# The join of a macaron block's first FFN and its attention: bias rows, layer-norm scales, combines and one weight load moved

### What does this kernel compute?

```python
x = x + 0.5 * ffn(layernorm(x))      # 16 experts of 512, top 2, and a shared expert of 2048
x = x + attention(layernorm(x))      # linear attention, 16 heads of 64
x = x + 0.5 * ffn(layernorm(x))      # the same weights
# attention: K = elu(h @ Wk.T + bk) + 1;  V = h @ Wv.T + bv;  KV = sum over tokens of K^T V
#            Q = elu(h @ Wq.T + bq) + 1;  out = (Q KV) / (Q . sum K) @ Wo.T + bo
```

### What was edited?

The bias rows of K and V move from the space of the shared weights into a result buffer (y2) that is free once its last scatter is done, so they are set and asked for before the last down product; only the ones column of V still waits for that. The pair buffers of the first FFN go from six to four, which leaves the place of Wq free, and Wq is asked for behind Wv and the ones column, where it waited for the last combine. In the attention's layer norm a group of scales covers two tiles in place of four. The last two units hold the combines of tiles 0 to 2 (0 in the last but one; 1, with the first scales, and 2 in the last); each K and V step t then has the combine of tile t+3, and every even step the scales of tiles t+2 and t+3. The waits for the drained banks move from before the first K product to before the first V product.

```diff
-        bk2 = sb("bk2", [2, D], BF16, o_sl)
-        bvr = sb("bvr", [1, D], BF16, o_sl + 2048)
+        bk2 = sb("bk2", [2, D], BF16, o_y + 8192)
+        bvr = sb("bvr", [1, D], BF16, o_y + 10240)
...
+NYP = (4, 6)
+LN_GRP = (4, 2, 4)
...
             e.wait_ge(d_h, N_G)
-            e.wait_ge(a_y, 2 * NR)
-            e.wait_ge(d_ad, 256)
-            e.wait_ge(d_ht, NR)
...
                 if t == 0:
                     e.wait_ge(s_wa[1], 16)
                     e.wait_ge(s_bk[1], 16)
+                    e.wait_ge(a_y, 2 * NR)
+                    e.wait_ge(d_ad, 256)
+                    e.wait_ge(d_ht, NR)
...
-                if t % 4 == 1 and t < 12:
-                    std(LN_AT, t // 4 + 1)
+                if t % 2 == 0 and t < 14:
+                    std(LN_AT, t // 2 + 1)
...
             def tail_point(f, n, p):
                 if n in (S_UNIT[7, 2], S_UNIT[7, 3]) and p in (2, 4):
-                    t = 2 * (n - S_UNIT[7, 2]) + p // 2 - 1
+                    t = 2 * (n - S_UNIT[7, 2]) + p // 2 - 1 - (f == FFN1)
+                    if t < 0:
+                        return
                     combine(f, t)
                     if f == FFN1:
                         stats(LN_AT, t)
-                    if f == FFN1 and t == 3:
+                    if f == FFN1 and t == 1:
                         scales(LN_AT, 0)
...
-                for c in ((4, 5), (6, 7))[t] if t < 2 else range(t + 6, min(t + 7, NTT)):
+                for c in range(t + 3, min(t + 4, NTT)):
                     combine(FFN1, c)
                     stats(LN_AT, c)
-                if t % 4 == 1 and t < 12:
-                    scales(LN_AT, t // 4 + 1)
+                if t % 2 == 0 and t < 14:
+                    scales(LN_AT, t // 2 + 1)
...
-            def attn_rows():
+            def bias_rows():
+                e.wait_ge(s_sc[2], 256)
+                e.memset(bk2[:, :], 1.0).then_inc(p_at, 1)
+                e.wait_ge(p_at, 1)
+                e.dma_start(bk2[0:1, :], b_r[0:1, :]).then_inc(s_bk[0], 16)
+                e.dma_start(bvr[:, :], b_r[1:2, :]).then_inc(s_bk[1], 16)
+
+            def v_ones():
                 e.wait_ge(e_d, N_D)
-                e.memset(bk2[:, :], 1.0).then_inc(p_at, 1)
                 for j in range(2):
                     e.memset(Vp[j][:, :, 64:65], 1.0).then_inc(p_at, 1)
-                e.wait_ge(p_at, 3)
-                e.dma_start(bk2[0:1, :], b_r[0:1, :]).then_inc(s_bk[0], 16)
-                e.dma_start(bvr[:, :], b_r[1:2, :]).then_inc(s_bk[1], 16)
                 e.dma_start(bor[:, :], b_r[2:3, :]).then_inc(s_bo, 16)

             ffn(FFN1)
+            bias_rows()
             e.wait_ge(s_yp[3], 32 * yp_count(FFN1, 3))
             attn_w(wk, 0)
             attn_w(wv, 1)
-            attn_rows()
+            v_ones()
+            attn_w(wq, 2)
             e.wait_ge(d_cb, NTT)
-            attn_w(wq, 2)
             attn_w(wo, 3)
...
-                if t >= 6:
-                    e.wait_ge(d_cb, f * NTT + t - 5)
+                if t >= NYP[f]:
+                    e.wait_ge(d_cb, f * NTT + t - NYP[f] + 1)
```

More of the change, by code:

```diff
@@ L27 @@
 FFN1, FFN2 = 0, 1
+NYP = (4, 6)
 LN_F1, LN_AT, LN_F2 = 0, 1, 2
+LN_GRP = (4, 2, 4)
+LN_G0 = (0, 4, 12)
 SCRATCH = 4096
@@ L273, in yp_count @@
         def yp_count(f, t):
-            return f * (3 if t % 6 < 4 else 2) + t // 6 + 1
+            return t // 4 + 1 if f == FFN1 else (4 if t % 6 < 4 else 0) + t // 6 + 1
         def slot(j):
@@ L590, in std @@
             def std(l, b):
-                e.wait_ge(d_mv, l * NTT + 4 * b + 4)
-                e.activation(sd[:, 4 * b:4 * b + 4], mv[:, 4 * b:4 * b + 4, 1], AF.Sqrt,
+                s = slice(LN_GRP[l] * b, LN_GRP[l] * b + LN_GRP[l])
+                e.wait_ge(d_mv, l * NTT + s.stop)
+                e.activation(sd[:, s], mv[:, s, 1], AF.Sqrt,
                              bias=eps[:, :]).then_inc(a_sq, 1)
@@ L596, in norm @@
                 i = l * NTT + t
-                e.wait_ge(d_rs, l * 4 + t // 4 + 1)
+                e.wait_ge(d_rs, LN_G0[l] + t // LN_GRP[l] + 1)
                 if i >= 4:
@@ L764, in stats @@
                 if l and t == 0:
-                    e.wait_ge(a_sq, l * 4)
+                    e.wait_ge(a_sq, LN_G0[l])
                 e.bn_aggr(mv[:, t, :], bst[:, t % 4, :]).then_inc(d_mv, 1)
             def scales(l, b):
-                i = l * 4 + b
-                s = slice(4 * b, 4 * b + 4)
+                i = LN_G0[l] + b
+                s = slice(LN_GRP[l] * b, LN_GRP[l] * b + LN_GRP[l])
                 e.wait_ge(a_sq, i + 1)
@@ L1009, in combine @@
                 i = f * NTT + t
-                e.wait_ge(s_yp[t % 6], 32 * yp_count(f, t))
+                e.wait_ge(s_yp[t % NYP[f]], 32 * yp_count(f, t))
                 e.wait_ge(d_ad, f * 256 + 8 * S0[S_UNIT[7, t // 4]] + 8)
                 e.wait_ge(d_g, f * NGATE + G_W)
-                e.scalar_tensor_tensor(x_sb[:, t, :], yp[t % 6][:, 0, :], wts[:, 0, t:t + 1], x_sb[:, t, :],
+                e.scalar_tensor_tensor(x_sb[:, t, :], yp[t % NYP[f]][:, 0, :], wts[:, 0, t:t + 1], x_sb[:, t, :],
                                        op0=ALU.mult, op1=ALU.add).then_inc(d_c0, 1)
                 e.wait_ge(d_c0, i + 1)
-                e.scalar_tensor_tensor(x_sb[:, t, :], yp[t % 6][:, 1, :], wts[:, 1, t:t + 1], x_sb[:, t, :],
+                e.scalar_tensor_tensor(x_sb[:, t, :], yp[t % NYP[f]][:, 1, :], wts[:, 1, t:t + 1], x_sb[:, t, :],
                                        op0=ALU.mult, op1=ALU.add).then_inc(d_cb, 1)
@@ L1317, in load_pair @@
                     e.wait_ge(s_wa[1], 16)
-                if t >= 6:
-                    e.wait_ge(d_cb, f * NTT + t - 5)
+                if t >= NYP[f]:
+                    e.wait_ge(d_cb, f * NTT + t - NYP[f] + 1)
                 for k in range(2):
-                    e.dma_start(yp[t % 6][:, k, :], ypair[k * T + t * 128:k * T + (t + 1) * 128, :]
-                                ).then_inc(s_yp[t % 6], 16)
+                    e.dma_start(yp[t % NYP[f]][:, k, :], ypair[k * T + t * 128:k * T + (t + 1) * 128, :]
+                                ).then_inc(s_yp[t % NYP[f]], 16)
             for t in range(NTT):
```

### What did one profiled run look like?

One profiled execution on the slowest core, in us unless ns is written; L12 is line 12 of the kernel. 1 busy time (PEld: TensorE's weight loads), 2 busy tenths in 40 slices (PEclk: granted clock), 3 DMA queues, 4 the chain that ended last, 5 costly groups with the idle time before them and its releaser, 6 DMA issues.

```text
span 1914.9 us, 27116 instructions; the slowest of 8 cores (1862.4 to 1914.9 us)
## 1 busy us (share of the span) xinstructions
PE 1615.5 (84%) x8770; PEld 757.3 (40%) x8770; DVE 837.1 (44%) x1397; ACT 576.1 (30%) x796; POOL 520.3 (27%) x565
## 2 busy tenths in 40 slices
PE   2698999898988899599999869898888989888891
PEld 1344444343434444234444434344443434434340
DVE  2477333332322333665246545853332333323258
ACT  3511222222322222155545533022222223222320
POOL 1002443344444442000000000044244444544400
PEclk9799999999999999899999989999999999999995
DMA  9735987958188384830430005455979485674569
GB/s 251 145 50 95 192 173 151 197 136 176 49 156 163 84 176 144 220 132 1 88 67 12 29 29 106 82 120 104 194 143 181 101 186 106 135 137 97 107 199 340
DMA packets 89412, 251.51 MB, mean 131 GB/s; under 512 B 40891, under 2 KB 40891, under 8 KB 75712
## 3 DMA queue, kind: packets, MB, share of 16 engines
q0 software_dynamic: 70704, 191.04, 50.5%
q1 hardware_dynamic: 16272, 50.34, 7.4%
q10 hardware_dynamic: 2304, 8.39, 1.3%
HBM read 738.28 MB, written 67.11 MB: 421 GB/s over the span
## 4 chain that ended last, share of the span: by engine, by line
PE 70%; DVE 8%; another core or an unknown queue 7%; issue 5%; ACT 5%; DMA 3%; ACTq 1%; DVEq 0%; POOL 0%; SPq 0%; POOLq 0%
PE pb L371 10%; PE pb L418 9%; PE pb L429 9%; PE pb L442 8%; PE pb L386 8%; PE pb L451 8%; PE pb L558 3%; PE pb L522 3%; PE pb L492 3%; PE pb L503 2%; ACT xgT L669 2%; PE pb L343 2%; DVE x_sb L1005 2%; DMA wst<-We,wli 2%
## 5 line engine op out<-in xcount | busy, mean ns | idle before, releaser
L1005 DVE SCALAR_TENSOR_TENSOR x_sb<-pb,wts,x_sb 128x512 f32<-128x512 f32 x512 | 352.9, 744 | 192.8 <-PE pb L371 183.2
L1193 POOL DMA_INDIRECT wst<-We,wli x282 | 280.4, 994 | 441.1 <-ACT y L641 125.6
L631 ACT ACTIVATE sg<-pb 128x512 bf16<-128x512 f32 x224 | 133.7, 597 | 568.1 <-PE pb L418 318.7
L371 PE MATMUL pb<-slab,hTs 128*128 128x512 bf16 x1024 | 256.8, 386 | 14.8 <-DVE x_sb L1005 7.3
L386 PE MATMUL pb<-wst,hT_r 128*128 128x512 bf16 x768 | 199.9, 407 | 70.8 <-DVE hT_r L1023 62.5
L418 PE MATMUL pb<-xnT,slab 128*128 128x512 bf16 x1024 | 250.1, 388 | 5.3 <-ACT xnT L610 3.9
L429 PE MATMUL pb<-xnT,slab 128*128 128x512 bf16 x1024 | 244.6, 382 | 2.3 <-DVE hTs L1030 2.3
L442 PE MATMUL pb<-wst,xgT 128*128 128x512 bf16 x768 | 185.6, 385 | 64.0 <-ACT xgT L669 63.9
L1030 DVE TENSOR_TENSOR hTs<-sg,pb 128x512 bf16<-128x512 bf16 x128 | 87.8, 686 | 270.9 <-PE pb L429 223.0
L641 ACT ACTIVATE y<-pb 128x512 f32<-128x512 f32 x192 | 114.6, 597 | 248.8 <-PE pb L386 213.0
L451 PE MATMUL pb<-wst,xgT 128*128 128x512 bf16 x768 | 181.4, 379 | 0.0
(11 more groups left out here) (145 smaller groups left out, 1381.5 us busy)
## 6 DMA issues: line engine op xcount, KB each, us to landing
yp<-ypair SPq DMA_DIRECT2D x64, 512.0 KB, 7.4
slab<-Ws POOLq DMA_DIRECT2D x48, 512.0 KB, 13.6
x_sb<-x_in ACTq DMA_DIRECT2D x16, 512.0 KB, 20.0
xnd<-xn SPq DMA_DIRECT2D x32, 256.0 KB, 5.1
out<-x_sb SPq DMA_DIRECT2D x16, 512.0 KB, 6.6
wst<-We POOLq DMA_DIRECT2D x6, 1024.0 KB
wst<-We,wli POOLq DMA_INDIRECT x282
wk<-Wa POOLq DMA_DIRECT2D x1, 2048.0 KB, 15.1
```

The costliest lines, as they stand in the source:

```text
L371: m = e.matmul(pb[2 + q % 4][:, :], hTs[:, sp, hc, (o // 2) * 128:(o // 2) * 128 + 128], w[:, 2, hc * 1024 + (o % 2) * 512: hc * 1024 + (o ...
L631: e.activation(sg[:, i % 2, :], pb[0][:, :], AF.Silu).then_inc(a_sg, 1)
L1005: e.scalar_tensor_tensor(xs, pb[2 + q % 4][:, :], wts[:, 2, t:t + 1], xs, op0=ALU.mult, op1=ALU.add).then_inc(d_ad, 1)
L1193: e.indirect_dma_start(out=wst[s][:, c, :], out_offset=None, in_=We[c][:, :], in_offset=bass.IndirectOffsetOnAxis(ap=wli[:, j:j + 1], axis=0),
```

### What were the times without the change?

| | before |
|---|---|
| median of 3 runs | 1961.97 us (1927.72 to 2011.6) |
| profiled execution | 1916.48 us, span 1914.9 us on core 5 |
| busy share of the span: PE, DVE, ACT, POOL | 84%, 44%, 30%, 27% |
| chain that ended last: PE, DVE, ACT | 70%, 8%, 5% |
| PE busy in 780 to 800 us | 5.72 of 20 us, clock 0.71 |
| PE busy in 800 to 820 us | 13.02 of 20 us, clock 0.77 |
| PE busy in 830 to 850 us | 16.27 of 20 us, clock 1.00 |
| PE busy in 850 to 970 us | 119.68 of 120 us, clock 1.00 |

### Did it help?

Faster: a run takes 1.0% less time than it did.

The changed kernel took 1912.43 us (median of 4 runs, 1909.91 to 1941.23); the kernel before now stands at 1949.03 us (4 runs, 1927.72 to 2011.6). The ratio is 0.9899 with a 95% interval of 0.9861 to 0.9937: about 1.0% faster, or some 19.5 us (1912.43 / 0.9899 = 1931.9). Executions in which the cores of one die are held back are left out of the ratio. One core's span says the same more closely. On core 6, where it was granted a clock of 0.95 or more, it was 1865 to 1873 us in ten executions of the kernel before (1895 in the profiled one, whose routed stretches were longer) and 1849 to 1851 us in the three of the changed kernel.

What follows compares the result with a forecast made beforehand. TensorE was taken to bound the kernel nearly everywhere but stand still at the join; 13 us there plus the 3.0 us wait made about 16 us less, under 1%. It predicted 1942 us, range 1898 to 1978.

Steps and rivals of the forecast that it cites:

- About 16 us less, faster by under 2%: Whole kernel: 13 us at the join plus the 3.0 us wait, under 1%; within 2% given 0.81.
- The wait for the bias row, 7.0 us, disappears: After the last down product: TensorE's 7.0 us idle goes, because the K bias row is already there.
- TensorE still restarts slowly: At the start of K: the first eight K products still take 3.57 us.
- 13 us up to the first K product: At the join: K begins at about 798 us in place of 810.91, 13 us sooner.
- The wait of 3.0 us in the K and V steps goes: At 841 us, blamed on tile 4's late scales: two-tile chains should end about 2 us before TensorE's transpose.
- Seven table swaps in the steps, the strongest way to slower: K and V steps: seven swaps and chains, each 3 us late, would lose 21 us against 13 won, giving about 1970.
- VectorE's queue as the reason for the late start: Last down product: half waits for adds behind one more combine and its statistics, from about 788.5 until about 794 us.
- Wq and the four pair buffers off the path: Wq's later request and the cut to four pair buffers stay off the path; no time counted for them.

### Why was the prediction right, and where its terms were off?

The main cause, stated outright: the kernel is about 20 us (1.0%) faster because TensorE stands still less where the first FFN hands over to attention, and two of the changes carry nearly all of it. Take the stretch on each core from the last routed up product to the last KV product, as the median of the eight cores. With the bias rows moved alone, and with them the waits for the drained banks, it fell from 231.7 to 221.7 us. With scales for two tiles added, the first of them one combine earlier, and the combines left in their old places, it fell to 212.8; with everything in the change, to 211.6. So the bias rows are worth 10.0 us, the groups of two 8.9, and the new places of the combines, the four pair buffers and the early Wq 1.2 together. With the bias rows alone put back into the changed kernel the stretch grew by 7.4 us. The parts don't add up exactly: TensorE waited 8.0 us for the row in the kernel before and 5.4 us with it put back (medians), and why it was less there stays open.

- **About 16 us less, faster by under 2%**: right in sign and about right in size. Measured: 20.1 us in the trace, ratio 0.9899 (0.9861 to 0.9937). The forecast of 1942 us lay 30 us above the measured 1912.43. It started from 1961.97 us, the median of three widely spread runs of before; with one run more that median is 1949.03. It took 20 us off where its own sum has 16, without a reason, so that it meets the measured 19.5 us there is luck. Its range of 1898 to 1978 us would have held an unchanged kernel too; what bears the forecast out is the stretches, not the time.
- **The wait for the bias row, 7.0 us, disappears**: right. It was 7.0 us on core 5 and 8.0 in the median. With the rows alone put back it was there again (5.6 us on core 5).
- **The term that was wrong: "TensorE still restarts slowly"**, with 3.57 us for the first eight K products, so that the sum counted nothing for it. In the changed kernel they took 1.89 us on three cores and 2.15 to 3.08 on five, and the time from the first K to the first V product fell from 6.1 to 4.8 us in the median: 1.3 us that the sum lacks. With the bias rows moved alone they took 1.89 us on all eight, and the gain was 1.8 us. In the kernel before, the granted clock was 1.00 (2.4 GHz) at the end of the last down product and 0.50 (1.2 GHz) when the wait for the row ended; with the row already there the K products followed at once at 1.00.
- **13 us up to the first K product**: 14.2 measured in the median (2.4 in the last units, 11.8 behind them). On the two cores whose timelines are shown it is 13.0, as forecast: core 3 of the changed kernel ended its routed part 2.3 us later than core 5 of before, and by that much later than forecast come the end of the second combine's statistics (786.06 us, forecast 784) and K (800.18, forecast 798). The rest is mostly the row, whose wait was shortest on core 5.
- **The wait of 3.0 us in the K and V steps goes**: right, but its reason was misread, and more went with it. The prediction blamed late scales of tile 4. The waiting tile was tile 3, whose scales had been there; its normalisation stood in ScalarE's queue behind a square root that waited for the statistics of tile 7. With groups of two no wait for a normalised tile is left in the steps. They fell by 5.7 us in the median, where the prediction had 3.0: 1.3 is the restart above, and the other 4.4 are the 3.0 us wait and what stood behind it. That was a further wait of 0.75 us on three cores of the kernel before, and on the other five a clock that fell to 0.50 (eight V products took 3.19 us on core 7, otherwise 1.89).
- **Seven table swaps in the steps, the strongest way to slower**: it didn't come. From the first K to the last KV product there were 15 table loads in place of 7. Each took 1.28 us, but TensorE was busy 131.69 of 132 us between 820 and 952 us. The Trainium skill, in "ScalarE activation tables: per-element evaluation and per-set limits", section "What a function is on this engine", puts two functions of different sets one load of 1283 ns apart; the trace agrees.
- **VectorE's queue as the reason for the late start**: right in mechanism. Half of the last down product waited 2.9 us for VectorE's adds, as forecast, and K began 4.3 us behind the first of them. With one combine fewer ahead of the adds that wait was gone and the join 4.0 us shorter, but the K and V steps grew by 4.4, as tile 2 was then late. With one combine more, in the last unit but one, and groups of two, the stretch was only 1.2 us longer, since VectorE had idle time there. The early first scales count by themselves: with all four combines left in the last two units, groups of two shortened the join from 21.8 to 17.2 us.
- **Wq and the four pair buffers off the path**: right. The first Q product followed the last KV product at once both before and after, and neither TensorE nor VectorE waited for a pair in the join or the steps. Neither change was run alone.

The moved waits for the drained banks weren't run alone. In the kernel with the bias rows alone the adds end at 802.35 us (796.61 + 5.74) and K starts at 800.43, so by this estimate about 1.9 us of its 10.0 hang on them.

### What carries over to other kernels?

Look at what a small transfer waits for: 2 KB rows that needed only a free place were asked for behind the last product of a stage, and cost a wait of 7.0 to 8.8 us and a slow restart. On an engine that works in order, a batched step (here one square root for four tiles) holds up work that doesn't need it, here by 3.0 us; make the batch no larger than what the next consumer needs. An operation moved off one critical stretch may only reappear in the next: sum both before counting a gain.

### What did the runs show of the hardware?

Not expected was how much the clock adds to a short wait, and how unevenly. Eight K products took 3.57 us behind a wait of 7.0 us, before which the granted clock was 1.00 (2.4 GHz), and 3.52 behind one of 5.64, against 1.89 us on all eight cores where only the bias rows were moved and K followed the down product at once. In the changed kernel K follows at once too, but the down product itself had waited 2.4 to 3.2 us for VectorE shortly before: from the first K to the first V product the granted clock was 1.00 on three cores and 0.78 to 0.94 on five. A wait of 3.27 us in the K and V steps, behind 15 us at full clock, left eight products at 3.14 us. The wait of 3.0 us in the third step of the kernel before was followed by a fall to 0.50 (1.2 GHz) on five cores and by none on three. So one and the same wait didn't cost the same on every core. In the kernel before, the late bias row came to 8.2 us of standing still and 1.8 us of slow running.
